# Last eight routed jobs of each expert stage at 128 rows, and the shared expert's rows stored turned

**Profile.** How to read it: one execution, slowest core, us unless ns; L and a number is a source line. 1 busy time by engine, 2 the same in 40 slices (tenths; PEclk the granted TensorE clock), 3 DMA queues, 4 the chain that set the end, 5 groups by cost and what they waited for, 6 DMA issues and landing times.

```text
span 1432.5 us, 40448 instructions
## 1 busy us (share of the span) xinstructions
PE 1235.2 (86%) x13472; PEld 1012.0 (71%) x13472; DVE 934.4 (65%) x3883; ACT 747.6 (52%) x2284; POOL 712.6 (50%) x679
## 2 busy tenths in 40 slices
PE   3777787579999938998988989889699999999997
PEld 1565566468999816666665666656599999999996
DVE  6888876545556568999989899986442222222278
ACT  1443343212232338888888888877444444444443
POOL 1034565676666613335656666664643555555400
PEclk9999788699999959999999999999799999999999
DMA  4101111357666410111111111110255777777565
GB/s 140 30 26 36 36 42 40 104 158 204 178 181 186 140 48 14 30 30 38 49 44 47 47 46 47 48 33 29 73 165 161 229 231 227 224 232 223 158 192 166
DMA packets 147652, 155.17 MB, mean 108 GB/s; under 512 B 19719, under 2 KB 120337, under 8 KB 147496
## 3 DMA queue, kind: packets, MB, share of 16 engines
q1 hardware_dynamic: 130088, 119.30, 29.6%
q0 software_dynamic: 17408, 33.87, 6.8%
HBM read 108.47 MB, written 46.70 MB: 108 GB/s over the span
## 4 chain that ended last, share of the span: by engine, by line
PE 55%; DVE 19%; ACT 8%; issue 7%; DVEq 5%; POOL 3%; DMA 1%; SPq 1%; POOLq 0%; ACTq 0%
PE bank L1464 17%; PE bank L1476 14%; PE bank L1628 4%; PE bank L1648 4%; PE bank L1678 3%; PE bank L1642 3%; PE bank L1448 2%; POOL xs L623 2%; DVE X L1173 2%; ACT queriesT L841 1%; PE bank L1660 1%; DVE xn L976 1%; PE bank L1513 1%; POOL ys L635 1%; DVE qk L989 1%
## 5 line engine op out<-in xcount | busy, mean ns | idle before, releaser
L635 POOL DMA_INDIRECT ys<-YT,spot x288 | 283.4, 984 | 217.4 <-DVE YT L1079 139.5
L1464 PE MATMUL bank<-XC,WT 128*128 128x256 f32 x1152 | 275.8, 383 | 2.9 <-DVE XC L1112 2.9
L655 POOL TENSOR_SCALAR_AFFINE_SELECT score<-score 128x2048 f32<-128x2048 f32 x64 | 146.3, 2287 | 204.0 <-DVE xn L1228 154.7
L1464 PEld LDWEIGHTS bank<-XC,WT 128*128 128x128 f32 x1152 | 209.8, 192 | 26.7 <-DVE XC L1112 3.8
L623 POOL DMA_INDIRECT xs<-xn,idx x128 | 123.5, 965 | 166.4 <-DVE idx L357 128.0
L701 ACT ACTIVATE HT<-bank,WT 128x256 f32<-128x256 f32 x288 | 121.0, 471 | 147.7 <-PE bank L1464 146.0
L1079 DVE TENSOR_TENSOR YT<-bank,BT 128x256 f32<-128x256 f32 x144 | 60.5, 420 | 199.3 <-PE bank L1476 199.0
L699 ACT ACTIVATE SG<-bank,WT 128x256 f32<-128x256 f32 x144 | 60.5, 471 | 170.1 <-PE bank L1464 170.1
L669 POOL DMA_INDIRECT xs<-xn,idx x128 | 126.2, 986 | 34.0 <-issue 31.6
L1476 PEld LDWEIGHTS bank<-WT,HT 128*128 128x128 f32 x1152 | 139.9, 192 | 3.7
L1476 PE MATMUL bank<-WT,HT 128*128 128x128 f32 x1152 | 140.2, 275 | 0.0
(11 more groups left out here) (242 smaller groups left out, 2659.0 us busy)
## 6 DMA issues: line engine op xcount, KB each, us to landing
WT<-w_exp SPq DMA_DIRECT2D x72, 514.5 KB, 3.2
XT<-xs SPq DMA_DIRECT2D x144, 130.0 KB, 2.5
WT<-w_exp SPq DMA_DIRECT2D x72, 258.5 KB, 2.7
got<-ys SPq DMA_DIRECT2D x64, 128.0 KB, 2.7
BT<-b_out SPq DMA_DIRECT2D x73, 64.0 KB, 3.5
ys<-YT,spot POOLq DMA_INDIRECT x288, 2.8
X<-x_in SPq DMA_DIRECT2D x8, 512.0 KB, 4.1
xs<-xn,idx POOLq DMA_INDIRECT x256, 2.4
```

What stands on the lines that cost most here:

```text
L635: g.indirect_dma_start(ys[n], bass.IndirectOffsetOnAxis(spot[m][:, a_:a_ + 1], 0), YT[m][:, a_, :], None, bounds_check=2 * TOKENS - 1, oob ...
L655: g.affine_select(out=all_scores, in_=all_scores, compare_op=ALU.is_ge, fill=0.0, base=0, pattern=[[0, H], [1, P]], channel_multiplier=-1)\
L1464: last = pe.matmul(hp[:, c, :], own[:, P * cc:P * (cc + 1)], XC[u], start=True, stop=True)
```

**Starting point.**

| what | value |
|---|---|
| median of 3 runs | 1439.39 us (1436.46 to 1439.88) |
| the profiled execution: its own time, its span | 1434.32 us, 1432.5 us |
| busy share of the span: TensorE, its weight loads, VectorE, ScalarE, GpSimd | 86%, 71%, 65%, 52%, 50% |
| TensorE's busy time in 420 to 500 us (expert stage 0) | 78.88 of 80 us, granted clock 1.00 |
| TensorE's busy time in 600 to 840 us (attention 1) | 216.70 of 240 us, granted clock 0.99 |
| ScalarE's copies into x2T (attention 1, one for a tile) | 64, starting from 567.4 to 1020.8 us |
| TensorE's busy time in 1060 to 1300 us (expert stage 1) | 240.00 of 240 us, granted clock 1.00 |
| TensorE's and VectorE's busy time in 1360 to 1433 us | 64.13 and 58.27 of 73 us |

**Task.**

```python
x = x + attention0(layernorm(x))      # linear attention, 16 heads of 8
# layer 0, top 2 of 8 experts
h = x @ W1[e].T + b1[e]; a, b = split(h)                 # 128 -> 2 x 256
eo = (a * sigmoid(b)) @ Wo.T + bo                        # 256 -> 128
x = x + sum(comb[..., e] * eo)
x = x + attention1(layernorm(x))      # causal, squared scores, rope
# layer 1, top 2 of 8 experts, and a shared one; input layernorm(x)
ffn = lambda x, w1, b1, w2, b2: gelu(x @ w1.T + b1) @ w2.T + b2   # 128 -> 512 -> 128
x = x + ffn(x, shared) + sum(we[e] * ffn(x, spec[e]))
```

**Patch.** Each expert stage keeps 72 routed jobs, but the first 64 have 256 rows and the last eight 128. A job table is now made in two steps: the first step gives an expert as many full jobs as its count of rows plus 127 contains, and a second one, worked out beside the second and third group of the stage, gives what is left to the half jobs. All operations of a half job, other than its loads of weights and bias, work on 128 rows, and it has one indirect send where a full job has two.

The rows of the shared expert are no longer stored by attention 1 from the normalised tile xn2, but from x2T, the tile turned by TensorE, which attention 1 makes for its router and which has a single buffer; ScalarE's next copy into it now waits for the store before. Expert stage 1 multiplies its shared jobs straight from the loaded XT, without flip and without the copy to XC. The last feature row in x2T holds ones; so the last row of the shared expert's up weights is subtracted from all of them once, at the end of expert stage 0.

```diff
@@ -17,6 +17,8 @@
...
+HALVES = E
+FULLS = ROUTED - HALVES
...
@@ -199,21 +201,29 @@
...
+        OPEN = (3, LEAD[1] + 1)
+        SMALL = tuple(lead + FULLS // UNROLL for lead in LEAD)
...
-            run(0)
-            if n == 0:
-                with eng.Fori(1, LAST[0]) as i:
-                    run(i)
-                run(LAST[0])
-            else:
-                for i in range(1, LEAD[1] + 1):
-                    run(i)
-                with eng.Fori(LEAD[1] + 1, TAIL) as i:
-                    run(i)
-                for i in range(TAIL, LAST[1] + 1):
-                    run(i)
+            for i in range(OPEN[n]):
+                run(i)
+            with eng.Fori(OPEN[n], SMALL[n]) as i:
+                run(i)
+            for i in range(SMALL[n], LAST[n] + 1):
+                run(i)
...
+        def blocks(n, i):
...
+            return 1 if isinstance(i, int) and SMALL[n] <= i < SMALL[n] + HALVES // UNROLL else ROWS // P
...
+        def sends(n, i):
...
+            groups = i - LEAD[n]
+            if not isinstance(i, int):
+                return 32 * groups
+            full = min(groups, FULLS // UNROLL)
+            return 32 * full + 16 * min(groups - full, HALVES // UNROLL)
...
@@ -226,6 +236,10 @@
...
+        def turns(n, i, m):
...
+            return use(i - LEAD[n], m)
...
@@ -362,58 +376,63 @@
         def table_step(v, n, part, k):
 
 
-            known = part == "early"
-            taking = n == 0
+            known, half = part == "early", part == "half"
+            taking = n == 0 or half
+            size = P if half else ROWS
...
-            first, count = (0, EARLY) if known else (EARLY if taking else 0, ROUTED - (EARLY if taking else 0))
...
+            first = FULLS if half else EARLY if taking and not known else 0
+            count = HALVES if half else EARLY if known else FULLS - first
...
+                v.tensor_scalar(whole, cnt, 0.0 if known else P - 1.0, None, ALU.add)
...
-                v.tensor_scalar(whole, whole, ROWS.bit_length() - 1, None, ALU.logical_shift_right)
+                v.tensor_scalar(whole, whole, size.bit_length() - 1, None, ALU.logical_shift_right)
...
+                v.scalar_tensor_tensor(til, taken[:, 0:E], -float(ROWS // size), til, ALU.mult, ALU.add)
...
+                v.scalar_tensor_tensor(row, jobs, float(size), jw[:, 1, 0:count], ALU.mult, ALU.add)
...
-                v.scalar_tensor_tensor(table[n][:, first:first + count], row, E / ROWS, own, ALU.mult, ALU.add)\
+                v.scalar_tensor_tensor(table[n][:, first:first + count], row, E / P, own, ALU.mult, ALU.add)\
...
@@ -486,11 +505,12 @@
             def load_rows(n, i, m, row):
...
-                    sp.wait_ge(s(f"b{n}_cols{m % 2}"), use(i - 1, m) + 1)
+                    sp.wait_ge(s(f"b{n}_h{m % 2}"), 2 * (use(i - 1, m) + 1))
...
-                sp.dma_start(XT[m][:, :, own], xs[n][at(row, ROWS), own].rearrange("(a p) d -> p a d", p=P))\
+                held = blocks(n, i)
+                sp.dma_start(XT[m][:, 0:held, own], xs[n][at(row, P * held), own].rearrange("(a p) d -> p a d", p=P))\
...
@@ -532,10 +552,15 @@
...
-            with sp.Fori(EARLY // UNROLL, LAST[0] + 1) as i:
+            sp.dma_start(flat(score[:, 0, 0, :, :]), w_exp1[E:E + 1, P - 1, 0:FF].rearrange("a f -> (a f)").partition_broadcast(P))\
+                .then_inc(s("bias_in"), 16)
+            with sp.Fori(EARLY // UNROLL, SMALL[0]) as i:
+                load_group(i)
+            sp.wait_ge(s("table0"), 3)
+            for i in range(SMALL[0], LAST[0] + 1):
...
-                sp.wait_ge(s(f"b0_st{m}"), 32 * (JOBS[0] // UNROLL))
+                sp.wait_ge(s(f"b0_st{m}"), sends(0, LAST[0] + 1))
...
@@ -547,11 +572,11 @@
...
                     def store(i, t):
...
-                        need(sp, s("a1_ln2"), i, t + 1)
-                        sp.dma_start(xs[1][at(X1_SHARED + SEQ * i + P * t, P), 1:D + 1], xn2[:, slot(i, t), 1:D + 1])\
+                        need(sp, s("a1_x2T"), i, t + 1)
+                        sp.dma_start(xs[1][at(X1_SHARED + SEQ * i + P * t, P), 1:P + 1], x2T[:, :])\
...
-                    stage(-2, store)
+                    stage(-3, store)
...
@@ -568,14 +593,17 @@
...
-            with sp.Fori(LEAD[1] + 1, TAIL) as i:
+            with sp.Fori(LEAD[1] + 1, SMALL[1]) as i:
+                load_group(i)
+            sp.wait_ge(s("table1"), 2)
+            for i in range(SMALL[1], TAIL):
...
-                        sp.wait_ge(s(f"b1_st{m}"), 32 * (JOBS[0] // UNROLL))
+                        sp.wait_ge(s(f"b1_st{m}"), sends(1, TAIL))
...
@@ -631,7 +659,7 @@
...
-                        for a_ in range(ROWS // P):
+                        for a_ in range(blocks(n, i)):
...
@@ -857,6 +886,8 @@
...
                 def copy_x2(i, t):
...
+                    done = T * i + t
+                    wait_earlier(a, s(f"a1_nat{(t - 1) % 4}"), 16 * ((done + 3) // 4))
...
@@ -696,9 +725,9 @@
...
-                                    last_ = a.activation(SG[u][:, c, :], hp[:, c, :], ACT.Sigmoid, bias=bias)
+                                    last_ = a.activation(SG[u][:, c, 0:rows], hp[:, c, 0:rows], ACT.Sigmoid, bias=bias)
...
-                                    last_ = a.activation(HT[u][:, cc, :], hp[:, c, :], ACT.Gelu_apprx_tanh, bias=bias)
+                                    last_ = a.activation(HT[u][:, cc, 0:rows], hp[:, c, 0:rows], ACT.Gelu_apprx_tanh, bias=bias)
...
@@ -1090,31 +1121,40 @@
...
                 def gate(i, m):
...
+                    k, u, rows = use(i, m), m % 2, P * blocks(n, i)
...
-                        last = v.scalar_tensor_tensor(HT[u][:, c, :], hp[:, c, :], WT[m][:, FF + c:FF + c + 1],
-                                                      SG[u][:, c, :], ALU.add, ALU.mult)
+                        last = v.scalar_tensor_tensor(HT[u][:, c, 0:rows], hp[:, c, 0:rows], WT[m][:, FF + c:FF + c + 1],
+                                                      SG[u][:, c, 0:rows], ALU.add, ALU.mult)
...
                 def columns(i, m):
-                    k, u = use(i, m), m % 2
-                    v.wait_ge(s(f"b{n}_xt{u}"), k + 1)
+                    k, u, rows = use(i, m), m % 2, P * blocks(n, i)
+                    if natural(n, i):
+                        return
+                    v.wait_ge(s(f"b{n}_xt{u}"), turns(n, i, m) + 1)
...
-                    v.tensor_copy(XC[u], banks[u][:, 0:ROWS]).then_inc(s(f"b{n}_cols{u}"), 1)
+                    v.tensor_copy(XC[u][:, 0:rows], banks[u][:, 0:rows]).then_inc(s(f"b{n}_cols{u}"), 1)
...
                 def add_pairs(step):
...
+                def first_rows():
...
+                    v.wait_ge(s("bias_in"), 64)
+                    v.tensor_tensor(WS[:, 0:FF], WS[:, 0:FF], flat(score[:, 0, 0, :, :]), ALU.subtract)\
+                        .then_inc(s("setup_done"), 1)
...
                 def dve_group(i):
...
@@ -1126,7 +1166,11 @@
...
-                                table_step(v, n, "late", 4 * m + part)
+                                table_step(v, n, "full", 4 * m + part)
+                                v.drain()
+                            elif isinstance(i, int) and i in (1, 2) and part % 2 == 0:
+                                v.drain()
+                                table_step(v, n, "half", 8 * (i - 1) + 2 * m + part // 2)
...
@@ -1146,6 +1190,8 @@
...
+                        if n == 0:
+                            first_rows()
...
@@ -1346,7 +1392,6 @@
...
                 def normalise2(i, t):
...
-                    wait_earlier(v, s(f"a1_nat{t % 4}"), 16 * (2 * i + t // 4))
...
@@ -1441,19 +1486,24 @@
             def experts(n):
                 def flip(i, m):
...
-                    k, u = use(i, m), m % 2
+                    u = m % 2
+                    if natural(n, i):
+                        return
...
-                    wait_earlier(pe, s(f"b{n}_cols{u}"), k)
-                    for a_ in range(ROWS // P):
+                    wait_earlier(pe, s(f"b{n}_cols{u}"), turns(n, i, m))
+                    for a_ in range(blocks(n, i)):
...
                 def up(i, m):
-                    k, u = use(i, m), m % 2
-                    pe.wait_ge(s(f"b{n}_cols{u}"), k + 1)
+                    k, u, rows = use(i, m), m % 2, P * blocks(n, i)
...
-                        pe.wait_ge(s("bias_in"), 48)
+                        pe.wait_ge(s("setup_done"), 4)
+                        pe.wait_ge(s(f"b{n}_x{m}"), 16 * (i + 1))
+                        columns = XT[m][:, :, 1:P + 1]
...
+                        columns = XC[u][:, 0:rows]
+                        pe.wait_ge(s(f"b{n}_cols{u}"), turns(n, i, m) + 1)
...
@@ -1461,7 +1511,7 @@
...
-                            last = pe.matmul(hp[:, c, :], own[:, P * cc:P * (cc + 1)], XC[u], start=True, stop=True)
+                            last = pe.matmul(hp[:, c, 0:rows], own[:, P * cc:P * (cc + 1)], columns, start=True, stop=True)
...
                 def down(i, m):
```

(61 more changed lines are left out.)

1 line of the change is left out of this document (removed).

**Forecast.** The prediction took TensorE to bound both expert stages, except VectorE in the last stretch. Savings of 15.8, 4.2 and 4.7 us made 24.7 us, of which one might be taken back: 1416 us, range 1404 to 1431.

**After the run.** Faster: a run takes 1.6% less time than it did.

The changed kernel takes 1414.09 us (median of 4, 1410.96 to 1417.88), the kernel before on the same chip 1437.93 us (median of 4): a ratio of 0.984, 95% interval 0.9815 to 0.9866. The profiled execution takes 1414.73 us, with a span of 1413.0 us.

A forecast was written before the change was run, and what follows sets the result against it.

The forecast's parts named there:

- less one, for the steps of the job table and a wait of ScalarE: Job table and attention: added table steps and ScalarE's extra wait may take back one us of the 24.7 us saved.
- 15.8 us to the half jobs: Both expert stages: half jobs at some 2.1 and 2.5 us, waiting for weights, save 8 x 0.74 + 8 x 1.23 us.
- 8.9 us to the shared jobs: Expert stage 1: about 19 TensorE-bound jobs save 4.2 us of transposes; about 13 VectorE-bound jobs in the last stretch save 4.7.
- the low end of the forecast: Both expert stages: half jobs run at TensorE's pace, 1.42 and 1.87 us at best; the kernel takes 1404 us.
- The strongest way to a slower time: Attention's copy into single x2T waits 0.5 us for stores in each of 64 tiles: 32 us, about 1447 us; held unlikely.

**Why the prediction was right, and where its terms were off.**

The measured outcome, 1437.9 to 1414.1 us, has two causes, and each was timed alone. With only the eight half jobs in each expert stage the kernel took 1428.3 us against 1438.9 us (ratio 0.9916, 0.9882 to 0.9951); with only the shared expert's rows stored turned it took 1431.8 us (ratio 0.9949, 0.992 to 0.9978). In the traces the gain lies in the two expert stages, where TensorE and at the end VectorE had next to no idle time to hide work in; the stage between them (attention 1, 515 us) kept its length to 0.1 us.

**The whole was right, by two errors that cancel.** The forecast was 24.7 us less one, for the steps of the job table and a wait of ScalarE; the measured difference of the medians is 23.8 us, its interval 19.3 to 26.6 us. That the two agree to 0.1 us is luck. The forecast gave 15.8 us to the half jobs and 8.9 us to the shared jobs. The landmarks of the two traces give 10.8 us (4.7 in stage 0, 5.2 and 0.9 in stage 1) and 11.2 us (3.1, 2.1 and 6.0). The 4.7 us of stage 0 are 6.9 us from the first half job on, less 2.2 us that the 64 full jobs ahead took longer (204.3 us in place of 202.1). The half jobs need not be the reason for that: with the turned rows alone, where no job is halved, these 64 jobs took 204.2 us. The steps added to the job table may have a part in it; what made it isn't shown. Without it the half jobs gave 13.0 us. All this is one pair of executions. The kernels with one part each give 12.1 us to the half jobs and 7.3 us to the shared ones by their ratios, with intervals of 7.1 to 17.0 and 3.2 to 11.5 us, so that the times alone don't settle which part was over- and which underrated. The profiled pair differs by 19.5 us only, since the stage ahead of both, too, happened to take 2.2 us longer after the change.

**Half jobs: mechanism half right, size too large in stage 1.** The prediction said that a half job keeps its weights, so that it can't run at TensorE's 1.42 or 1.87 us; it put it at 2.1 and 2.5 us, waiting for weights. Measured in the changed kernel were 2.4 us in stage 0 and 3.0 us in stage 1 (stretches of 19.4 and 24.7 us for eight jobs, less the 0.4 and 0.9 us that the last full job's down products take beyond a half job's). What TensorE waits for is not the weights themselves but the 65 KB of rows, which stand behind weights in the one queue that issues loads. The chain of waits of the changed kernel in stage 1 (start us, us, what; SPq is the issuing queue: L524 the bias load, DMA XT the rows; L1495 transposes, L1514 up, L1526 down):

```profile
1308.81 1.24 SPq L524
...
1310.86 4.38 DMA XT<-xs
...
1315.28 0.47 PE bank L1495
1315.75 1.71 PE bank L1514 x8
1317.46 1.71 PE bank L1526 x8
...
1324.26 4.09 DMA XT<-xs
...
1328.72 0.90 PE bank L1514 x8
1329.62 0.89 PE bank L1526 x8
```

The rows are issued only when the weights and the bias of the job before are, which wait for the result of the job four before that, and then they take 4.38 us to land. With five columns of the weights loaded in place of all, the stretch of stage 1 took 18.6 us, where the kernel with half jobs alone, at the same full clock, took 22.1 us and the changed kernel 24.7 us; the rows landed in 1.9 us (median of both stages) in place of 2.5 and 3.2 us. So the weights ahead are what makes the rows late. The Trainium skill, page "DMA: Bandwidth & Descriptors", section "Queues, rings and completion order", says that each DMA engine consumes the descriptors of a ring in their order; these landing times fit that, though they don't show the order by itself. With the rows of the half jobs loaded ahead of all this, TensorE stood before the up products instead, until 0.09 us after the weights' landing in stage 0 and the bias's in stage 1, and the stretch of stage 1 still took 20.6 us. There the DMA engines were near their limit as well: with the half jobs alone they were busy 0.97 of 1322 to 1328 us, at 291 GB/s, and the 643.5 KB that a half job loads take some 2.3 us at that rate (an estimate). So the low end of the forecast, half jobs at TensorE's pace, was out of reach in stage 1 with these loads.

**In stage 0 no single wait sets the pace.** Its half jobs take 2.2 to 2.4 us each (stretches of 18.2 to 19.8 us for eight, less 0.4) with light weights, with more send buffers, or with early rows alike. Only rows loaded early and eight send buffers more, together, brought the stretch from 19.4 down to 16.2 us, and what then holds up the products is the landing of the weights, 2.9 to 3.2 us after their issue. It was no gain for the kernel: the four full jobs beside which the rows were loaded waited for rows of their own and took 4.4 us longer, more than the 3.2 us that the half jobs gained. What is seen in the changed kernel is VectorE waiting for earlier sends and TensorE for rows in turn. From its timeline (idle time and releaser in brackets):

```profile
484.56 0.22 DVE L1126 SCALAR_TENSOR_TENSOR spot<-XT,WT 128x1 int32<-128x1 f32 x1 [1.29 <-DMA ys<-YT,spot]
...
484.67 0.33 PE L1495 MATMUL bank<-K,XT 128*128 128x128 f32 x1 [1.16 <-DMA XT<-xs]
```

A reading that fits, but that was not tested by itself: four buffers gave a full job of 2.84 us four times that for the round of load, work and send; a half job has half of it, and rows, weights and sends all come near that limit at once.

**A gain that the prediction had not: fewer sends.** Stage 0 ends when GpSimd's last send has landed. Before, that send left 4.9 us after TensorE had begun its last down products; with eight sends fewer it left 2.2 us after. Of the 6.9 us that stage 0 gained from the first half job on, 2.7 us lie there, behind TensorE's last products, and 4.2 us in the half jobs' own pace (23.6 to 19.4 us).

**A cost that the prediction had not: the clock.** After its longest wait, 2.98 us for rows in stage 1, TensorE ran at half its clock, and the up and down products of a half job took 1.71 us each in place of 0.90 and 0.89 us. Stretches of the changed kernel (busy us and counts by engine, granted clock, DMA share, GB/s):

```profile
1307.00:1313.00 6.00, 5.30 (x48) 5.11 (x46) 1.79 (x7) 2.28 (x8) 3.41 (x5) 1.00 0.68 206
1315.00:1321.00 6.00, 5.72 (x27) 5.72 (x28) 1.05 (x5) 1.87 (x6) 0.93 (x2) 0.50 0.46 145
1321.00:1332.00 11.00, 8.60 (x74) 8.26 (x74) 2.41 (x11) 4.94 (x18) 3.58 (x5) 1.00 0.70 215
```

0.50 is the lower of the two levels, 1.2 GHz. Three groups of products at 0.8 us more each are some 2.5 us, two thirds of what the half jobs of stage 1 fell short of their forecast in this execution (9.8 us forecast, 6.1 us found). In the run of the half jobs alone TensorE's longest wait in this stretch was 1.5 us, the clock stayed at 1.00, and the stretch took 22.1 us. But there the clock fell in stage 0, after a wait of 2.33 us:

```profile
493.94 0.33 PE L1480 MATMUL bank<-K,XT 128*128 128x128 f32 x1 [2.33 <-DMA XT<-xs]
...
496.23 1.91 PE L1497 MATMUL bank<-XC,WT 128*128 128x128 f32 x8
```

```profile
496.00:498.00 2.00, 2.00 (x12) 2.00 (x11) 1.01 (x5) 0.00 (x0) 1.44 (x2) 0.50 0.61 172
```

**Shared jobs: right where named, and 3 us more at the start.** The forecast counted transposes of 0.22 us in the jobs that TensorE bounds and VectorE's copy in the last stretch, where the pace was to fall from 3.97 us to TensorE's 3.5. It fell to 3.61 us: VectorE still sets it, with a margin of 0.1 us. The forecast's own numbers had said so: without its copy of 0.34 us VectorE needs 3.63 us a job. Its sum took 0.36 us a job, which is what was measured and not what a fall to 3.5 us would give (0.47), so the term was right with the wrong engine named. The jobs behind the routed ones gave 6.0 us. What the forecast missed is the first job. Before, it waited for a copy on VectorE, which came to it only after its last routing steps and their empty drains; without the copy its up products start 6.5 us after the attention's last copy into x2T, before 10.0 us. By the first down products 3.1 us of that are kept.

**The strongest way to a slower time did not come.** It was the store out of the single x2T holding up ScalarE in each tile. ScalarE waited 2.0 us in 3 of 64 tiles. The lines of the tile x2T in the changed kernel:

```profile
L807 ACT ACTIVATE x2T<-bank x64: 277/277/279, 565.9 to 1018.5; 127x128 f32<-127x128 f32 x64
...
  DMA xs<-x2T: 2.0, 3
...
DMA to landing us min/median/max: 1.6/2.0/3.1
```

A store lands in 2.0 us, and the next copy comes some 7 us later. Only the last three tiles come faster, 2.2 to 2.4 us apart, and the three waits are theirs: the margin is in the pace of the tiles, not in the store.

**What to carry to other kernels.**

Half the rows in a job are not half the time: 26 us of TensorE's work left the half jobs (8 x 1.42 and 8 x 1.87 us), and 10 to 13 us of that came off the time by the traces, since buffers, issue order and landing times keep their length while the job shrinks. Before cutting jobs short, set the landing time of each load, counted from what releases its issue, against the work that is left to hide it; look whether small loads stand behind large ones in one queue, and whether one semaphore counts a load that is needed now together with one that is needed later. Time a whole stage and not the stretch that was mended: loads moved ahead can hold up the jobs beside which they run. A copy that is taken off a busy engine is worth most where that engine sets the pace, or where the first job of a stage stands behind that engine's last work of the stage before.

**What was not expected of the hardware.**

A load of 65 KB issued behind 514 KB of weights and 64 KB of bias took 4.38 us to land at its longest on the chain (the median of such loads is 3.2 us), where the stores of x2T, 64 KB each, took 2.0 us. And a single wait of 2.98 us was followed by half the clock for the three groups of products behind it, so that the wait cost some 2.5 us more than its own length. The length of the wait alone doesn't tell when that happens: in expert stage 0 of the same kernel products ran at full speed after a wait of 2.42 us, and with the half jobs alone an up group took 1.71 us, at half the clock, after one of 2.33 us.
